# Expert routing with counts taken from one-hot rows, router exponentials as powers on GpSimd, eight row buffers and unrolled expert programs

### What does this kernel compute?

```python
h = _L0_tok_ref(x, L0_tok_gamma, L0_tok_beta, L0_tok_W, L0_tok_b)
h = jnp.concatenate([h, txt], axis=1)
h = h + _L0_attn_ref(_layernorm(h, axis=-1), L0_attn_w_attn, ...)
h = h + _L0_ffn_ref(_layernorm(h, axis=-1), L0_ffn_router_w, L0_ffn_w1, L0_ffn_w2)

# _L0_ffn_ref, E = 8 experts, top 2, D = 192, DFF = 768
x = inputs.reshape(-1, D)
N = x.shape[0]
logits = x @ router_w.T
probs = jax.nn.softmax(logits.astype(jnp.float32), axis=-1)
weights, sel = jax.lax.top_k(probs, TOP_K)
...
def mlp(w1e, w2e):
    return jax.nn.gelu(toks @ w1e) @ w2e
ys = jax.vmap(mlp)(w1, w2)
gate = (weight_flat * valid.astype(weight_flat.dtype)).astype(toks.dtype)
res = ys[expert_flat, jnp.arange(cap)] * gate[:, None]
out = jnp.zeros((N, D), dtype=inputs.dtype).at[token_idx].add(res)
```

### Which lines change?

- The last two steps' tokens enter the expert counts by matmuls of ones with their one-hot rows, where before VectorE first added them to the running sum `acc16`. The counts (`pe_cnt`, then `dv_tab` at 1) now come ahead of the softmax parts of routing of these steps.
- The router's exponentials of the last three steps are powers of e on GpSimd; ScalarE loads its gelu table once.
- `xr` has eight buffers, block 4 is loaded as soon as the memory behind its buffer is free, and SyncE reads each table value just ahead of the transfer that uses it.
- GpSimd's order was: scatters of the last two steps, then additions 0, 1, 2 and on. It is: addition 0, a wait for both steps' routing (`dv_gate`), four scatters, addition 1, four scatters, additions 2 and on.
- TensorE's and VectorE's work around blocks 0 to 4 is put in another order, and the loops of SyncE, ScalarE, VectorE and GpSimd over blocks 5 to 20 are unrolled.

The buffers and SyncE:

```diff
+        euler = sb("euler", [P, 1], F32)
...
+        xr += [ya[:, 8 * D + 2 * ROW * i:8 * D + 2 * ROW * (i + 1)].rearrange("p (h w) -> p h w", h=2) for i in range(4)]
+        assert 8 * D + 8 * ROW <= 3 * (N + 2 * S) // 2
         itab = sb("itab", [1, 128], I32)
 
 
         (ld_c, ld_halo, ld_tw, ld_row, ld_wa, ld_wp, pads_in, out_st) = [sem(n) for n in (
             "ld_c", "ld_halo", "ld_tw", "ld_row", "ld_wa", "ld_wp", "pads_in", "out_st")]
-        slot_ld = [sem(f"slot_ld{i}") for i in range(4)]
...
+        ac_h0, dv_few, ac_mT, ac_y, ld_bq, po_sm, dv_gate = [sem(n) for n in ("ac_h0", "dv_few", "ac_mT", "ac_y", "ld_bq", "po_sm", "dv_gate")]
...
+        def added(k):
+
+            return sum(32 if n < LARGE else 16 for n in range(k % 4, k + 1, 4))
...
-            def table(at, n, top):
...
-            def slot(s, p, r):
-
-                if not isinstance(s, int) or s >= 4:
-                    sp.wait_ge(y_st[p], (s - p) * 8)
-                if isinstance(s, int) and s >= LARGE:
-                    sp.dma_start(xr[p][:, 0, :], routed[bass.ds(r, P), :]).then_inc(slot_ld[p], 16)
...
+            def slot(s):
+
+                r = value(s, SPARE)
+                if s >= 8:
+                    sp.wait_ge(y_st[s % 4], added(s - 8))
+                if s >= LARGE:
+                    sp.dma_start(xr[s % 8][:, 0, :], routed[bass.ds(r, P), :]).then_inc(slot_ld[s % 8], 16)
                 else:
-                    sp.dma_start(xr[p], routed[bass.ds(r, SR), :].rearrange("(p h) w -> p h w", h=2)).then_inc(slot_ld[p], 16)
-
-            sp.wait_ge(dv_early, 1)
-            first_slots = table(0, EARLY, SPARE)
+                    sp.dma_start(xr[s % 8], routed[bass.ds(r, SR), :].rearrange("(p h) w -> p h w", h=2)).then_inc(slot_ld[s % 8], 16)
+
             sp.wait_ge(row_st, 16 * 4 * (STEPS - 2))
             sp.wait_ge(pads_in, 16)
+            sp.wait_ge(dv_early, 1)
             for s in range(4):
-                slot(s, s, first_slots[s])
+                slot(s)
+
+            sp.wait_ge(pe_V, 2 * STEPS)
+            slot(4)
             sp.wait_ge(dv_h, 2 * STEPS + 2)
             residual_rows(STEPS - 1)
             for u in range(2):
...
             sp.wait_ge(dv_tab, 1)
-            for r in table(64, E, SPARE - SR):
-                sp.dma_start(routed[bass.ds(r, SR), :].rearrange("(p h) w -> p h w", h=2), padrow).then_inc(pads_in, 16)
+            for n in range(E):
+                sp.dma_start(routed[bass.ds(value(64 + n, SPARE - SR), SR), :].rearrange("(p h) w -> p h w", h=2), padrow).then_inc(pads_in, 16)
             sp.wait_ge(dv_tab, 2)
             sp.wait_ge(pads_in, 16 * (E + 1))
             sp.wait_ge(row_st, 16 * 4 * (STEPS + 1))
-            with sp.Fori(0, (LARGE - EARLY) // 4) as j:
-                for n in range(4):
-                    s = j * 4 + (EARLY + n)
-                    slot(s, (EARLY + n) % 4, nc.sync.value_load(itab[0:1, bass.ds(s, 1)], min_val=0, max_val=SPARE))
+            for s in range(EARLY, LARGE):
+                slot(s)
             sp.wait_ge(dv_tab, 3)
-            for n, r in enumerate(table(LARGE, SMALL, SPARE)):
-                slot(LARGE + n, (LARGE + n) % 4, r)
+            for s in range(LARGE, SLOTS):
+                slot(s)
```

TensorE:

```diff
+            def post_rank(i, b, r=two, ahead=None):
...
+                    if ahead:
+                        for a in range(2):
+                            mm(o, ones16[:], ahead.a16[:, a, :], start=False, stop=False)
...
-                pe.wait_ge(slot_ld[p], ((s - p) * 4 + 16))
-                if counted(s):
+            def slot_t(s, rows=SR):
+                p = s % 8
+                pe.wait_ge(slot_ld[p], (s - p) * 2 + 16)
...
-            pe.wait_ge(dv_early, 1)
-            es = experts_of(0, EARLY)
-            slot_t(0, 0)
             pe.wait_ge(dv_few, 1)
             post_t(STEPS - 2, 1)
             pe.wait_ge(dv_h, 2 * STEPS - 1)
             out_project(2 * STEPS, 0, lambda j: oti[:, j, 0, :])
-            slot_t(1, 1)
-            post_router(STEPS - 2, 1)
+            pe.wait_ge(dv_early, 1)
+            es = experts_of(0, EARLY)
             out_project(n, PV, lambda j: ot[1][:, j, 0:TXT])
             pe.wait_ge(dv_h, 2 * STEPS)
             out_project(2 * STEPS + 1, 0, lambda j: oti[:, j, 1, :])
+            slot_t(0)
+            post_router(STEPS - 2, 1)
             pe.wait_ge(po_split, 4 * E)
-            up(0, 0, es[0])
+            up(0, 0, es[0], SR, (0, 1))
+            slot_t(1)
+            up(0, 0, es[0], SR, (2, 3))
             post_rank(STEPS - 2, 1)
             pe.wait_ge(dv_h, 2 * STEPS + 1)
             post_t(STEPS - 1, PV, rowb_last)
-            up(1, 1, es[1], SR, (0, 1, 2, 3))
+            up(0, 0, es[0], SR, (4, 5))
             pe.wait_ge(dv_h, 2 * STEPS + 2)
             post_t(STEPS, 0, rowb_end)
+            up(1, 1, es[1], SR, (0, 1))
             post_router(STEPS - 1, PV)
+            up(1, 1, es[1], SR, (2, 3))
+            post_router(STEPS, 0, x2_last)
             up(1, 1, es[1], SR, (4, 5))
-            post_router(STEPS, 0, x2_last)
+            slot_t(2)
             down(0, 0, es[0], SR, (0,))
             post_rank(STEPS - 1, PV, other)
+            post_rank(STEPS, 0, ending, other)
+
+            all_rows = [acc16] + [r.a16[:, u, :] for r in (other, ending) for u in range(2)]
+            for a, rows in enumerate(all_rows):
+                last = mm(bank[0][0:1, COUNT:COUNT + E], ones16[:, 0:1], rows, start=a == 0, stop=a == len(all_rows) - 1)
+            last.then_inc(pe_cnt, 1)
             down(0, 0, es[0], SR, (1,))
-            slot_t(2, 2)
-            up(2, 0, es[2], SR, (0, 1))
-            pe.wait_ge(dv_pos, STEPS)
-            post_rank(STEPS, 0, ending)
-            up(2, 0, es[2], SR, (2, 3, 4, 5))
-            down(1, 1, es[1], SR, (0,))
-            pe.wait_ge(dv_pos, STEPS + 1)
-            mm(bank[0][0:1, COUNT:COUNT + E], ones16[:, 0:1], acc16, start=True, stop=True).then_inc(pe_cnt, 1)
-            down(1, 1, es[1], SR, (1,))
-            slot_t(3, 3)
-            up(3, 1, es[3])
-            down(2, 0, es[2])
-            slot_t(4, 0)
-            up(4, 0, es[4])
-            down(3, 1, es[3])
+            for s in range(2, EARLY):
+                up(s, s % 2, es[s])
+                if s + 1 < EARLY:
+                    slot_t(s + 1)
+                    down(s - 1, (s - 1) % 2, es[s - 1])
+            down(EARLY - 2, (EARLY - 2) % 2, es[EARLY - 2])
             pe.wait_ge(dv_tab, 2)
             es = experts_of(EARLY - 1, 5)
-            slot_t(5, 1)
+            slot_t(EARLY)
```

ScalarE:

```diff
+                    nc.scalar.preload_act_table(ACT.Gelu_apprx_tanh)
...
+            post_x2(STEPS - 2, 1)
+            image_sums(2 * STEPS - 1, 1)
             slot_x(0, 0)
-            post_x2(STEPS - 2, 1)
             slot_x(1, 1)
-            image_sums(2 * STEPS - 1, 1)
-            post_exp(STEPS - 2)
-            nc.scalar.preload_act_table(ACT.Gelu_apprx_tanh)
             gelus(0, 0, SR, (0, 1))
             post_x2(STEPS - 1, PV)
             gelus(0, 0, SR, (2,))
-            gelus(1, 1, SR, (0,))
             post_x2(STEPS, 0, x2_last)
-            gelus(1, 1, SR, (1, 2))
+            gelus(1, 1)
+            slot_x(2, 0)
             slot_y(0, 0)
-            slot_x(2, 0)
-            nc.scalar.preload_act_table(ACT.Exp)
-            post_exp(STEPS - 1, other)
-            post_exp(STEPS, ending)
-            nc.scalar.preload_act_table(ACT.Gelu_apprx_tanh)
             gelus(2, 0)
+            slot_x(3, 1)
             slot_y(1, 1)
-            slot_x(3, 1)
             gelus(3, 1)
+            slot_x(4, 0)
             slot_y(2, 2)
-            slot_x(4, 0)
             gelus(4, 0)
             slot_y(3, 3)
-            with act.Fori(0, (LARGE - EARLY) // 4) as j:
-                for n in range(4):
-                    gelus(j * 4 + (EARLY + n), (EARLY + n) % 2)
+            for s in range(EARLY, LARGE):
+                gelus(s, s % 2)
```

VectorE:

```diff
+                    if isinstance(i, int) and i >= STEPS - 2:
+                        dve.wait_ge(po_sm, i - (STEPS - 3))
+                    else:
+                        dve.wait_ge(ac_sm, i + 1)
...
+                if r is two:
+                    for u in range(n):
+                        link(v.tensor_tensor(acc16, acc16, r.a16[:, u, :], ALU.add))
+                else:
+
+                    link(last)
...
-                if not isinstance(s, int) or s >= 4:
-                    dve.wait_ge(y_st[p], (s - p) * 8)
+                if s >= 4:
+                    dve.wait_ge(y_st[s % 4], added(s - 4))
                 for h in range(rows // P):
-                    last = v.tensor_scalar(yb[p][:, h, :], bank[7][:, D * h:D * h + D], xr[p][:, h, ROW_GATE:ROW_GATE + 1], None, ALU.mult)
...
-            for b in range(3):
-                low_g(0, 0, b)
-            r = None
+            low_g(0, 0, 0)
+            low_g(0, 0, 1)
+            r = e = None
             for part in range(5):
```

(148 more changed lines are left out.)

11 lines of the change are left out of this document (3 added, 8 removed).

### What did one profiled run look like?

How to read it: one execution, slowest core, us unless ns; L and a number is a source line. 1 busy time by engine, 2 the same in 40 slices (tenths; PEclk the granted TensorE clock), 3 DMA queues, 4 the chain that set the end, 5 groups by cost and what they waited for, 6 DMA issues and landing times.

```text
span 438.0 us, 13650 instructions
## 1 busy us (share of the span) xinstructions
PE 358.1 (82%) x4711; PEld 285.1 (65%) x4711; DVE 269.2 (61%) x844; ACT 204.3 (47%) x443; POOL 206.6 (47%) x282
## 2 busy tenths in 40 slices
PE   0898677798898888888877866769999999999690
PEld 0697345466565655655656756549898998989570
DVE  3987546569888888888886938214354454544330
ACT  4415237556565646565624664314445354454230
POOL 4663102816564646565643546522345354453522
PEclk9959589899999999999999989679999999999996
DMA  8954102422332414141013112841444343443421
GB/s 235 247 152 110 52 2 74 129 74 83 103 105 80 119 61 125 55 126 55 0 56 95 46 47 55 192 79 16 66 56 65 53 63 61 57 63 39 56 29 18
DMA packets 29324, 35.04 MB, mean 80 GB/s; under 512 B 3602, under 2 KB 25539, under 8 KB 29283
## 3 DMA queue, kind: packets, MB, share of 16 engines
q1 hardware_dynamic: 20931, 26.32, 21.7%
q0 software_dynamic: 8352, 8.14, 12.9%
HBM read 22.54 MB, written 11.91 MB: 79 GB/s over the span
## 4 chain that ended last, share of the span: by engine, by line
PE 53%; DVE 14%; ACT 10%; DMA 10%; issue 8%; SPq 2%; POOL 2%; POOLq 0%; DVEq 0%; ACTq 0%
PE bank L826 11%; PE bank L811 11%; PE bank L561 6%; DMA out<-xt,area 4%; ACT area L971 4%; PE bank L633 3%; PE bank L635 3%; DMA area<-routed_rows 3%; PE bank L647 3%; PE bank L602 2%; ACT area L954 2%; PE bank L498 2%; PE bank L515 2%; PE bank L796 2%; POOL out L1810 1%
## 5 line engine op out<-in xcount | busy, mean ns | idle before, releaser
L1810 POOL DMA_INDIRECT out<-xt,area x46 | 71.8, 1561 | 93.1 <-DVE xt L1512 61.3
L811 PE MATMUL bank<-area,w1s 128*128 128x256 f16 (+1 forms) x750 | 89.8, 277 | 4.3 <-ACT area L1085 3.5
L811 PEld LDWEIGHTS bank<-area,w1s 128*128 x750 | 72.7, 102 | 17.1 <-issue 5.2
L1078 ACT ACTIVATE area<-bank 128x512 f16<-128x512 f32 (+1 forms) x75 | 42.3, 564 | 88.6 <-PE bank L811 86.6
L826 PE MATMUL bank<-w2s,area 128*128 x828 | 73.3, 246 | 1.6 <-issue 1.0
L1494 DVE TENSOR_TENSOR area<-area 128x512 f16<-128x512 f32 (+1 forms) x75 | 46.0, 643 | 40.7 <-ACT area L1079 40.7
L826 PEld LDWEIGHTS bank<-w2s,area 128*128 128x128 f16 x828 | 65.9, 98 | 5.3 <-issue 2.5
L1745 POOL DMA_INDIRECT routed_rows<-area x36 | 36.7, 1021 | 45.4 <-DVE area L1369 37.1
L561 PE MATMUL bank<-xt,wqk 128*128 (+1 forms) x255 | 43.1, 307 | 1.5 <-DVE xt L1223 0.8
L1079 ACT ACTIVATE area<-bank 128x512 f32<-128x512 f32 (+1 forms) x75 | 41.9, 559 | 0.0
L971 ACT ACTIVATE area<-bank 128x432 f32<-128x432 f32 x64 | 30.6, 539 | 17.8 <-PE bank L602 17.8
(11 more groups left out here) (242 smaller groups left out, 641.0 us busy)
## 6 DMA issues: line engine op xcount, KB each, us to landing
stage<-a_w SPq DMA_DIRECT2D x16, 384.0 KB, 3.3
area<-routed_rows SPq DMA_DIRECT2D x21, 196.0 KB, 2.4
stage<-a_w SPq DMA_DIRECT2D x16, 192.0 KB, 3.4
w2s<-a_tok_w SPq DMA_DIRECT2D x3, 720.0 KB, 13.8
routed_rows<-area SPq DMA_DIRECT2D x9, 196.0 KB, 4.0
h<-a_txt SPq DMA_DIRECT2D x2, 768.0 KB, 14.9
area<-a_w SPq DMA_DIRECT2D x8, 192.0 KB, 3.4
out<-h SPq DMA_DIRECT2D x8, 192.0 KB
```

The lines of the kernel that those rows point to most:

```text
L811: last = mm(o, w, xe[q][:, t, 0:rows], start=n == 0, stop=n == 4)
L1078: actf(chunks_of(gh[q], b, rows), src, ACT.Gelu_apprx_tanh)
L1810: g.indirect_dma_start(out[:, :], bass.IndirectOffsetOnAxis(ap=xr[p][:, h, ROW_ID:ROW_ID + 1].bitcast(U32), axis=0), yb[p][:, h, :], None, ...
```

### How fast was the old version?

| what | before |
|---|---|
| time, median of three runs | 439.59 us |
| time of the profiled execution | 439.98 us |
| its span | 438.0 us |
| TensorE busy | 358.1 us (82%) |
| VectorE, ScalarE, GpSimd busy | 269.2, 204.3, 206.6 us |
| TensorE busy in 300:400 (windows of the large blocks, 100 us) | 98.04 us |
| the two matmul lines of the expert part, `up` and `down` | 89.8 and 73.3 us |
| GpSimd's 46 indirect additions to `out` | 71.8 us, 1561 ns each |
| GpSimd's 36 indirect scatters to `routed` | 36.7 us, 1021 ns each |

### Faster or slower?

Change in run time: -3.3%.

The changed kernel takes 423.56 us in the median (422.07 to 427.06, four runs) beside 439.51 us of the kernel before in the same comparison (435.95 to 439.77, four runs). The ratio is 0.9667, with a 95% interval of 0.9584 to 0.9749. It is faster by 16 us between the medians (11 to 18 us by the ratio's interval), where 12 were forecast.

A forecast was written before the change was run, and what follows sets the result against it. TensorE was taken to set the pace past attention. Block 5 gives 9 us, the clock 2, small blocks 1, loop ends at most 1: 13, less 1 for the additions' chain, so 12 us and 427.5 us, range 421 to 435.

The forecast's parts named there:

- What held block 5 back before: Ahead of block 5: SyncE stores pads late, first loading block 4, whose buffer waits for addition 0; rows land at 290.1 us.
- What holds it back after: Ahead of block 5: GpSimd's queue ends last, near 273 us; scatters land near 278, rows near 281, 9 us earlier.
- The early counts: Ahead of block 5: counts no longer wait for softmax and positions; with block 4's own buffer, pads land near 271 us.
- The clock: TensorE around block 5, 250:285 and 285:300: fewer gaps raise the granted clock of 0.77 there, worth about 2 us.
- The large blocks: TensorE's short gap at each fourth block: if other engines' loop ends cause it, unrolling gives at most 1 us.
- the chain of additions: GpSimd's serial additions: next follows after 7.17 us, no faster than TensorE's block; can absorb the last microsecond of gain.
- The small blocks: Small blocks of the expert part: they no longer wait for row buffers, about 1 us.
- The powers: GpSimd's powers for 16 logits: may cost a microsecond or two, as may the gate ahead of the scatters.
- The larger programs: Engines' unrolled programs: they add instruction fetches, a cost given no size.

### Why was the prediction right in direction, and where its sizes were off?

The main cause of the gain is the eight row buffers. Put into the kernel before together with unrolled loops, and nothing else, they gave 421.73 us (ratio 0.9657), and the whole change gave 423.56 (0.9667); the unrolled loops alone gave 438.51 us beside 437.99 (1.0011, no difference). The change took 16 us off 439.5 between the medians, 11 to 18 by the ratio's interval; 12 were forecast (427.5 us, range 421 to 435). So the total fits, and the traces show which of its terms were right. The buffers are not the only way to a gain: taken out of the changed kernel they cost only 5.7 us (429.25), since the other parts of the change then give some 7 us.

Positions below are taken from the profiles. Executions reach the first statistics of attention at 92.4 to 97.3 us by chance; the changed kernel was 3.45 us earlier there than the kernel before.

- **What held block 5 back before.** The prediction said that SyncE stored the pads late because it first loaded block 4, whose buffer waited for addition 0. This was right, and only half of it. With the pads stored first and all else as before, they went out 12.4 us earlier (8.6 without the difference in the start), but the time fell by 3.8 us only, for TensorE then waited 5.0 us for block 4 itself. Both waits come from block 4's missing buffer: with eight buffers and unrolled loops block 5 came 11.9 us earlier than with unrolled loops alone. The prediction also misread a row: at 276.93 us the first pad store is issued, its value loads lie just ahead of it, and the 4.52 us from 282.02 are the landing of the last store alone. No term hung on it.
- **What holds it back after.** The prediction said GpSimd's queue, addition 0, four scatters, addition 1, four scatters, from 257 us to 273 by the clock of the trace before, with the scatters landed near 278 and block 5's rows there near 281. The queue was the right one: with all scatters ahead of the additions the kernel took 412.79 us, so the two additions between the scatters cost 10.8 us (10.5 between the profiles without the start). The size was partly luck. Shifted by the 3.45 us of the start, the queue began at 257.0 and ended at 276.6, 3.6 us later than forecast, but the last scatter had landed 1.4 us after that and not 5, at 278.0. Block 5's rows were there at 281.6; the gain at block 5 was 8.5 us where 9 were forecast.
- **The early counts.** The prediction counted them among the causes. With the additions between the scatters they bring nothing measurable: computed 5 us later, the time was 424.23 us. They ended a wait that was not the last one. With all scatters first the changed kernel was 8.9 us faster than the kernel before with eight buffers and unrolled loops, where the scatters stand first too; how much of that is the counts' was not tried.
- **The clock.** This step failed: a rise of the granted clock "worth about 2 us". Before, TensorE waited 4.33 us for block 4's rows and 3.35 us for block 5's, and behind each the 30 matmuls of the block's first product (`up`) ran at the lower level, 1.2 GHz: 6.30 and 6.06 us, where they take 3.45 at 2.4 GHz. In the changed kernel the two waits are one of 8.5 us, and block 5's `up` again took 6.30 us, at a granted clock of 0.52. Block 4's `up` was back at 3.45 us, but TensorE only came the sooner to its wait for block 5. In 285:300 the clock did rise, from 0.77 to 0.98, for the slow stretch now ends by 286. Where the wait itself went, the time came back too: 3.45 us for block 5's `up` with the scatters first, and with eight buffers in the kernel before.
- **The large blocks.** Forecast was at most 1 us from the loops' ends, taken back by the chain of additions, which was read as no faster than 7.17 us an addition. It measured 3.6 us (6.81 to 6.57 us a block, fifteen times), and it was the buffers: unrolled alone the period was 6.85 us, with four buffers in the changed kernel 6.76. The prediction sought the gap at each fourth block in the program. In 295:400 of the trace before TensorE waits twice for rows (1.0 us) and three times at a short issue gap (1.0 us), and with eight buffers both kinds are gone, without the other parts too. The chain took nothing back: additions can follow each other at 5.6 us, and in the trace before addition 1 already followed addition 0 after 5.76 us (267.89 to 273.65).
- **The small blocks.** Forecast 1 us, measured 2.6 us from addition 20 to the end. They no longer wait for buffers, and now the additions follow at 3.7 to 3.8 us, one landing after the other.
- **The powers.** "A microsecond or two each": they took 2.90 us each, and two of them stand in GpSimd's queue ahead of addition 0 and of the scatters. Their price alone was not tried. The larger programs, the other cost that was feared, took nothing measurable: with the loops unrolled alone the ratio was 1.0011.

The sum, then: block 5, 8.5 us (forecast 9), nothing from the clock behind it (2), large blocks 3.6 and small ones 2.6 (2 together, less 1 for the chain), and -0.4 us between. That makes 14.3 us, and 17.7 us between the spans with the start's 3.45. The 2 us of the clock that did not come were outweighed by blocks that gave 5 us more than forecast. It stays open why the start of an execution takes 92.4 us in some and 97.3 in others. The granted clock in 20:30 differs with it (0.53 in the kernel before, 1.00 in the same kernel with one later line moved, which reaches that point through the same code), but it is not all: the run with the scatters first had 1.00 there, then 0.50 in 40:50, and came at 94.55 us.

### What carries over to other kernels?

Look at what a row buffer's release waits for, not only at how often it stalls: here a load stood in a queue ahead of stores that needed nothing from it, so one missing buffer delayed two chains. When several parts of a change ease the same place, test the cheapest alone, for they don't add up: by their ratios the buffers gave 3.4% and the other parts 1.7% by themselves, and 3.3% together. In a queue that is never empty, work that someone else waits for goes first; moving the scatters ahead of two additions was worth 10.8 us, two thirds as much as the whole change, and only then did the other parts bring anything on top of the buffers.

### What did the runs show of the hardware that was not expected?

- A power on GpSimd of 128x16 float32 values took 2.90 us (two: 5.87), and one of 128x2 values 0.72 us.
- An addition of 256 rows to `out` follows the one before it at 5.6 us at the least (375.92 to 381.48 in the run with the scatters first), and one of 128 rows at 3.7 us. The Trainium skill, DMA: Bandwidth & Descriptors, Anatomy of one DMA, has a fixed cost of about 2.0 us, most of it the receipt from memory, and bytes at 436 GB/s on top; for 96 KiB that makes 2.2 us, an estimate. The indirect additions here landed a median of 3.5 us after their issue, and the measurement decides.
- One wait of 8.5 us cost more than its length: the 30 matmuls behind it took 6.30 us (granted clock 0.52), and 3.45 us where the wait was 1.6 us (1.00). The cost does not simply grow with the wait: behind 4.33, 4.23 and 5.02 us ahead of block 4 the same matmuls took 6.30, 4.86 and 4.97 us in three kernels.
